# Placing tokens into expert slots: row one-hots replaced by row steps, undone by one product at the end

**Trace summary.** The page is one execution under the profiler, slowest core; times in us unless marked ns, Lnnn a source line. Parts: engine busy times, 40 slices in busy tenths (PEclk is TensorE's granted clock), DMA queues, the critical chain, the costliest instruction groups (busy, mean ns, idle before and its releaser), DMA issues. The chain is left out here.

```text
span 2877.4 us, 54562 instructions
## 1 busy us (share of the span) xinstructions
PE 2636.5 (92%) x17803; PEld 1099.0 (38%) x17803; DVE 2236.1 (78%) x4355; ACT 2197.9 (76%) x3178; POOL 687.2 (24%) x886
## 2 busy tenths in 40 slices
PE   5799999979999999999999999999999984999971
PEld 5499955512222222222222222222222262999641
DVE  6777768768888888888888888888888768777554
ACT  4644435579999999999999999999999955444320
POOL 2566667400000000000000000000000014666576
PEclk9999999989999999999999999999999985999986
DMA  6555545520010010010010010010000026555444
GB/s 185 152 172 171 167 132 151 137 46 5 3 26 5 3 26 5 3 26 5 3 26 5 3 26 5 3 27 3 3 8 29 3 91 190 163 170 170 128 126 121
DMA packets 132311, 195.62 MB, mean 68 GB/s; under 512 B 22566, under 2 KB 99558, under 8 KB 130694
## 3 DMA queue, kind: packets, MB, share of 16 engines
q1 hardware_dynamic: 104240, 116.85, 14.6%
q0 software_dynamic: 27648, 75.53, 9.5%
q10 hardware_dynamic: 192, 0.15, 0.0%
HBM read 124.80 MB, written 67.50 MB: 67 GB/s over the span
## 5 line engine op out<-in xcount | busy, mean ns | idle before, releaser
L1757 ACT ACTIVATE RB<-psS 128x1024 f32<-128x1024 f32 x1856 | 1701.9, 1489 | 3.3 <-PE psS L1677 3.2
L1723 PE MATMUL psO<-RB,values 128*32 128x512 f32 x7424 | 990.4, 606 | 0.1
L1677 PE MATMUL psS<-WE 51*128 51x512 f16 x3712 | 674.1, 386 | 35.9 <-SPq L1642 8.2
L1677 PEld LDWEIGHTS psS<-WE 51*128 51x128 f16 x3712 | 177.2, 92 | 1084.7 <-ACT RB L1757 1060.3
L1777 DVE TENSOR_SCALAR scaled<-psO 128x512 int32<-128x512 f32 x384 | 264.6, 689 | 167.3 <-PE psO L1677 163.1
L675 POOL DMA_INDIRECT xg<-xn_d,index x320 | 305.2, 954 | 176.5 <-issue 160.8
L701 PE MATMUL psH<-xgt,chosen 128*128 128x128 f32 x2560 | 342.6, 277 | 0.0
L701 PEld LDWEIGHTS psH<-xgt,chosen 128*128 128x128 f32 x2560 | 315.4, 194 | 0.8 <-issue 0.7
L788 ACT ACTIVATE gate<-psH 128x128 f32<-128x128 f32 x320 | 88.8, 278 | 248.8 <-PE psH L701 243.6
L1723 PEld LDWEIGHTS psO<-RB,values 128*32 128x32 f32 x7424 | 146.2, 108 | 251.7 <-issue 248.9
L710 PE MATMUL psO<-WE,hid 128*128 x640 | 191.0, 381 | 0.5 <-ACT ob L792 0.5
(11 more groups left out here) (249 smaller groups left out, 3220.0 us busy)
## 6 DMA issues: line engine op xcount, KB each, us to landing
pair_d<-ob SPq DMA_DIRECT2D x320, 128.0 KB, 1.9
WE<-part_d SPq DMA_DIRECT2D x84, 128.0 KB
xn_d<-ws SPq DMA_DIRECT2D x64, 128.0 KB, 1.7
WE<-in_W SPq DMA_DIRECT2D x2, 4096.0 KB, 24.0
part_d<-raw SPq DMA_DIRECT2D x32, 256.0 KB, 2.8
xg<-xn_d,index POOLq DMA_INDIRECT x320
RA<-in_x SPq DMA_DIRECT2D x8, 512.0 KB, 7.3
head_d<-sums SPq DMA_DIRECT2D x128, 32.0 KB, 1.7
```

The lines of the kernel that those rows point to most:

```text
L1677: return pe.matmul(ps, K[r][rows, kt * P:(kt + 1) * P], Q[r][rows, first:first + BLK], start=True, stop=True)
L1723: last = pe.matmul(psO[g % 2][32 * j:32 * (j + 1), :], values[:, r, j % 2, kt, :], weights, start=(kt == 0), stop=(kt == order(g)[-1]))
L1757: act.activation(probs[m % RING], psS[m % HELD][:, :], ACT.Exp, scale=SCALE).then_inc(sem("exped"), 1)
```

**Old kernel.**

| | us |
|---|---|
| median of 3 runs | 2879.14 (2876.77 to 2879.18) |
| the profiled execution: its span | 2877.4 |
| layer 0: first `at_tile` starts, `tok_f` (L639) starts | 78.30, 120.52 |
| layer 1: first `at_tile` starts, `tok_f` (L639) starts | 2398.16, 2439.20 |
| granted TensorE clock over the placement, layer 0, layer 1 (share of full) | 1.00, 0.50 |
| layer 0, 78.00 to 121.00: busy PE, DVE, ACT, POOL | 34.31, 39.27, 39.71, 23.06 |
| layer 1, 2395.50 to 2440.50: busy PE, DVE, ACT, POOL | 27.41, 40.37, 39.71, 23.59 |

**Reference program.**

```python
x = x + 0.5 * ffn(layernorm(x)); x = x + attn(layernorm(x)); x = x + 0.5 * ffn(layernorm(x))
# ffn, E = 32, TOP_K = 4, C = CAP_FACTOR * T * TOP_K // E
scores = softmax(xf @ Wg); weights, indices = top_k(scores, TOP_K)
for e in range(E):
    pos = jnp.nonzero(pair_expert == e, size=C, fill_value=P)[0]     # which (token, choice) pairs chose e
    tok = jnp.where(valid, pair_token[safe], 0)
    out = swiglu(xf[tok], W1[e], W2[e], W3[e]) * w[:, None]
    y = y.at[tok].add(out)
```

**Patch.** A row one-hot becomes a step: minus on the rows below `lo`, plus from `lo` on. GpSimd makes the step of k = 0 by one instruction with two operations (is_ge, subtract 0.5: plus or minus 0.5, made good by a doubled token number, `twice`), ScalarE the steps of k = 1, 2 and 3 by one Sign each; VectorE makes only `at_tile`. The sum of products in PSUM (`heaped`) then holds, in row q, the steps' sums. One matmul in fp32 at the end with the matrix `apart` (0.5 on the diagonal, -0.5 beside it, and one 0.5 in a corner) takes the difference of neighbouring rows, which gives back what the one-hots gave; VectorE copies the sum out of PSUM before it. The opening product that put an offset into the bank, and the closing product of zeros, are gone. The loops of VectorE, ScalarE and GpSimd, which ran on registers over pairs of tiles, are written out (TensorE's was before).

```diff
@@ gpsimd @@
-                pool.memset(units[:, :], 1.0).then_inc(sem("late_consts"), 1)
-                pool.memset(shares[:, :], float(T // 2 // P)).then_inc(sem("late_consts"), 1)
                 pool.iota(filler_i[:, :], pattern=[[1, NJ]], base=1, channel_multiplier=14).then_inc(sem("late_consts"), 1)
-                pool.memset(zeros[:, :], 0.0).then_inc(sem("late_consts"), 1)
-                pool.memset(zrow[:, :], 0.0).then_inc(sem("late_consts"), 1)
+                pool.memset(apart[:, :], 0.0).then_inc(sem("apart"), 1)
+                for n, (value, base_at) in enumerate(((0.5, 0), (-0.5, 1), (0.5, 1 - P))):
+                    pool.wait_ge(sem("apart"), n + 1)
+                    pool.affine_select(out=apart[:, :], in_=apart[:, :], compare_op=ALU.not_equal, fill=value,
+                                       base=base_at, pattern=[[-1, P]], channel_multiplier=1).then_inc(sem("apart"), 1)
...
                 pool.wait_ge(sem("lo_ready"), 1)
-                pool.sem_inc(sem("row_onehot"), 1)
-                with pool.Fori(0, NT // 2) as i:
-
-                    pool.wait_ge(sem("row_onehot"), i * 2 + 1)
-                    pool.tensor_copy(lo_now[:, :, :], lo_f[:, bass.ds(i * 2, 2), 0:1]).then_inc(sem("row_fetched"), 1)
-                    pool.wait_ge(sem("row_fetched"), i + 1)
-                    for w in range(2):
-
-                        pool.wait_ge(sem("placed"), i * (2 * TOPK) + (w * TOPK + 1))
-                        carried(pool, sem("seen_row"))
-                        pool.tensor_scalar(at_row[:, w * TOPK, :], iota_h[:, 0:P], lo_now[:, w, :], None,
-                                           ALU.is_equal).then_inc(sem("row_onehot"), 1)
+                for t in range(NT):
+                    if t >= 2:
+                        pool.wait_ge(sem("placed"), (t - 2) * TOPK + 1)
+                    pool.tensor_scalar(at_row[:, t % 2 * TOPK, :], iota_h[:, 0:P], lo_f[:, t, 0:1], 0.5,
+                                       ALU.is_ge, ALU.subtract).then_inc(sem("pool_steps"), 1)
@@ scalar @@
                 act.wait_ge(sem("lo_ready"), 1)
-                act.sem_inc(sem("act_onehot"), TOPK)
-                with act.Fori(0, NT // 2) as i:
-                    for w in range(2):
-                        for k in range(TOPK // 2):
-                            act.wait_ge(sem("act_onehot"), i * TOPK + (w * (TOPK // 2) + k + 1))
-                            act.activation(apart[:, w * (TOPK // 2) + k, :], iota_h[:, 0:P], ACT.Abs, bias=neg_lo[:, bass.ds(i * 2 + w, 1), k + TOPK // 2])\
-                               .then_inc(sem("apart"), 1)
-                        for k in range(TOPK // 2):
-                            b = w * TOPK + TOPK // 2 + k
-                            act.wait_ge(sem("apart"), i * TOPK + (w * (TOPK // 2) + k + 1))
-                            act.wait_ge(sem("placed"), i * (2 * TOPK) + (b + 1))
-                            carried(act, sem("seen_act"))
-                            act.activation(at_row[:, b, :], apart[:, w * (TOPK // 2) + k, :], ACT.Relu, scale=-1.0, bias=one[:, :])\
-                               .then_inc(sem("act_onehot"), 1)
+                for t in range(NT):
+                    for k in range(1, TOPK):
+                        if t >= 2:
+                            act.wait_ge(sem("placed"), (t - 2) * TOPK + (k + 1))
+                        act.activation(at_row[:, t % 2 * TOPK + k, :], midway[:, :], ACT.Sign, bias=neg_lo[:, t, k:k + 1])\
+                           .then_inc(sem("act_steps"), 1)
@@ tensor @@
-                pe.wait_ge(sem("late_consts"), 5)
-                pe.matmul(psI[:, 0:NJ], units[:, :], shares[:, :], start=True, stop=False)
-                pe.sem_inc(sem("placed"), 2 * TOPK)
                 for t in range(NT):
                     for k in range(TOPK):
                         b = t % 2 * TOPK + k
-                        pe.wait_ge(sem("onehot"), t * TOPK + (k + 1))
+                        pe.wait_ge(sem("tile_onehot"), t * TOPK + (k + 1))
                         if k == 0:
-                            pe.wait_ge(sem("row_onehot"), t + 2)
-                        elif k >= TOPK // 2:
-                            pe.wait_ge(sem("act_onehot"), t * (TOPK // 2) + (k - TOPK // 2) + 1 + TOPK)
-                        pe.matmul(psI[:, 0:NJ], at_row[:, b, :], at_tile[:, b, :],
-                                  start=False, stop=False, skip_group_check=True).then_inc(sem("placed"), 1)
-                pe.matmul(psI[:, 0:NJ], zeros[:, :], zrow[:, :], start=False, stop=True).then_inc(sem("all_placed"), 1)
+                            pe.wait_ge(sem("pool_steps"), t + 1)
+                        else:
+                            pe.wait_ge(sem("act_steps"), t * (TOPK - 1) + k)
+                        pe.matmul(psI[:, 0:NJ], at_row[:, b, :], at_tile[:, b, :], start=(t == 0 and k == 0),
+                                  stop=(t == NT - 1 and k == TOPK - 1)).then_inc(sem("placed"), 1)
+                pe.wait_ge(sem("apart"), 4)
+                pe.wait_ge(sem("heaped"), 1)
+                pe.matmul(psR[:, 0:NJ], apart[:, :], heaped[:, :], start=True, stop=True).then_inc(sem("all_placed"), 1)
@@ vector @@
+                        mark(v.tensor_scalar(midway[:, :], iota_i[:, 0:P], 0.5, None, ALU.add))
...
-                        mark(v.scalar_tensor_tensor(number[:, :], number[:, :], 0.0, number[:, :], ALU.is_ge, ALU.add))
+                        link(v.scalar_tensor_tensor(number[:, :], number[:, :], 0.0, number[:, :], ALU.is_ge, ALU.add))
+                        mark(v.tensor_scalar(twice[:, :], number[:, :], 2.0, None, ALU.mult))
...
-                with v.Fori(0, NT // 2) as i:
-                    for w in range(2):
-                        for k in range(TOPK):
-                            t, b = i * 2 + w, w * TOPK + k
-                            v.wait_ge(sem("placed"), i * (2 * TOPK) + (b + 1))
-                            if k == 1:
-                                v.tensor_scalar(at_row[:, b, :], iota_h[:, 0:P], lo_f[:, bass.ds(t, 1), k], None, ALU.is_equal)
-                            v.tensor_scalar(at_tile[:, b, :], iota_h[:, :], hi_f[:, bass.ds(t, 1), k], number[:, bass.ds(t, 1)],
-                                            ALU.is_equal, ALU.mult).then_inc(sem("onehot"), 1)
-
+                for t in range(NT):
+                    for k in range(TOPK):
+                        if t >= 2:
+                            v.wait_ge(sem("placed"), (t - 2) * TOPK + (k + 1))
+                        size = twice if k == 0 else number
+                        v.tensor_scalar(at_tile[:, t % 2 * TOPK + k, :], iota_h[:, :], hi_f[:, t, k:k + 1], size[:, t:t + 1],
+                                        ALU.is_equal, ALU.mult).then_inc(sem("tile_onehot"), 1)
+
+                v.wait_ge(sem("placed"), NT * TOPK)
+                v.tensor_copy(heaped[:, :], psI[:, 0:NJ]).then_inc(sem("heaped"), 1)
...
-                link(v.scalar_tensor_tensor(tok_f[:, :], psI[:, 0:NJ], float(T // 2), filler[:, :], ALU.is_equal, ALU.mult))
-                link(v.tensor_tensor(slot_token[:, 0:NJ], psI[:, 0:NJ], tok_f[:, :], ALU.add))
+                link(v.scalar_tensor_tensor(tok_f[:, :], psR[:, 0:NJ], 0.0, filler[:, :], ALU.is_equal, ALU.mult))
+                link(v.scalar_tensor_tensor(slot_token[:, 0:NJ], psR[:, 0:NJ], float(T // 2), tok_f[:, :], ALU.add, ALU.add))
```

More of the change, by code:

```diff
@@ L249, in route @@
         ones = sb(f"ones{L}", [P, P], BF16, c)
[L250 to L253, removed]
+        apart = sb(f"apart{L}", [P, P], F32, c)
+        heaped = sb(f"heaped{L}", [P, NJ], F32, c)
         filler_i = sb(f"filler_i{L}", [P, NJ], I32, c)
@@ L266, in route @@
         number = sb(f"number{L}", [P, NT], F32, c)
+        twice = sb(f"twice{L}", [P, NT], F32, c)
         pf = sb(f"pf{L}", [P, NT, TOPK], F32, c)
@@ L269, in route @@
         lo_f = sb(f"lo_f{L}", [P, NT, TOPK], F32, c)
-        lo_now = sb(f"lo_now{L}", [P, 2, 1], F32, c)
         hi_f = sb(f"hi_f{L}", [P, NT, TOPK], F32, c)
         neg_lo = sb(f"neg_lo{L}", [P, NT, TOPK], F32, c)
-        apart = sb(f"apart{L}", [P, TOPK, P], F16, c)
-        one = sb(f"one{L}", [P, 1], F32, c)
+        midway = sb(f"midway{L}", [P, P], F16, c)
         at_row = room[:, U * D:U * D + TOPK * P].bitcast(F16).rearrange("p (k q) -> p k q", k=2 * TOPK)
@@ L339, in _ @@
                 pool.memset(ones[:, :], 1.0)
-                pool.memset(one[:, :], 1.0)
                 pool.memset(earlier[:, :], 1.0).then_inc(sem("consts"), 1)
@@ L585, in _ @@
                         mark(v.tensor_copy(iota_h[:, :], iota_i[:, :]))
+                        mark(v.tensor_scalar(midway[:, :], iota_i[:, 0:P], 0.5, None, ALU.add))
                         mark(v.tensor_copy(number[:, :], number_i[:, :]))
                     if s == NT + LOGITS:
-                        v.wait_ge(sem("late_consts"), 3)
+                        v.wait_ge(sem("late_consts"), 1)
```

(3 more changed lines are left out.)

**Forecast.** The placement was taken to be on the path, with VectorE's four `at_tile` setting its new pace. Savings of 8.9 and 7.7 us made 16.6 together; 16 off the median gave 2863 us, between 2854 and 2872.

**Outcome.** Change in run time: -0.64%.

The changed kernel takes 2859.50 us (median of 4 runs, 2858.40 to 2861.14) against 2878.53 us before: the ratio is 0.9936, with a 95% interval from 0.9924 to 0.9948. That is 18.4 us by the ratio; 16 us had been forecast, and 2863 us between 2854 and 2872.

A forecast was written before the change was run, and what follows sets the result against it.

The forecast's parts named there:

- The placement is on the path, and what it loses comes off in full: Placement, both layers: nothing else runs beside it and `experts` waits for its end; 42.2 and 41.0 us before.
- VectorE and ScalarE set the old pace of 1.3 us a tile together: Placement before the change: both engines are busy for over nine tenths of it, 1.3 us a tile.
- Four `at_tile` 0.25 us apart set the new pace, 1.0 us a tile, 32 us: VectorE in the changed placement: four `at_tile` a tile remain and set the pace, 32 us a layer.
- an aside of the prediction: VectorE's loop: if its registers held up the 0.25 us between starts, written-out code is faster; no size given.
- ScalarE stays close behind at 0.9 us a tile: ScalarE in the changed placement: three instructions a tile for four, 0.30 us each, 29 us a layer.
- GpSimd's one step at 0.63 us stays below both: GpSimd in the changed placement: its step at 0.63 us stays below VectorE's and ScalarE's time a tile.
- The slower ending that was named: GpSimd's two operations take twice 0.63 us and set the pace: 44.7 us a layer, 2885 us in all; slower 0.03.
- The end grows by 0.9 us a layer: Placement's end: PSUM copy, fp32 product, its weights and signals come, the closing product goes; about 0.9 us more.
- The sum of about 33.3 us a layer: Whole placement after the change: about 33.3 us in each layer, from 42.2 and 41.0 us.

**Why the prediction was right.**

The gain was forecast as 16 us and came out as 18.4 us by the ratio of the runs (0.9936; medians 2859.5 and 2878.5 us), inside the range. Point by point:

- *The placement is on the path, and what it loses comes off in full.* Held. The two placements became 17.35 us shorter in the traces (42.22 to 32.75 and 41.04 to 33.16 us), the time 18.4 us; the difference is within what untouched stretches vary by from one kernel to another (2274.7 to 2277.6 us for the stretch between the placements). No other engine is at work beside it; DMA traffic is, for about the first 18 us of each placement, before and after alike.
- *VectorE and ScalarE set the old pace of 1.3 us a tile together.* Held in part: they took turns. In layer 0 VectorE came last before 126 of the 128 products; in layer 1 it was ScalarE, whose four instructions 0.315 us apart take 1.26 us a tile, and VectorE's last `at_tile` was ready 1.76 us before the last product began. The register loops belong to the old pace too. The main cause of the gain is that VectorE lost one instruction in five and its register loop at the same time (1.30 us a tile before in layer 0, 0.96 after), with ScalarE and GpSimd relieved enough to keep up. Put back alone into the changed kernel, the fifth VectorE instruction lengthens the two placements by 6.0 and 5.5 us, and VectorE's loop alone by 7.9 and 3.6 us. Done alone to the old kernel, written-out loops take 5.9 us off the placements (time 0.9976 of before) and steps in loops 5.2 us (0.9985), against 17.35 us for both.
- *Four `at_tile` 0.25 us apart set the new pace, 1.0 us a tile, 32 us.* Held, in part by luck: they are 0.241 and 0.245 us apart, 30.9 and 31.3 us from the first to the end of the last, and TensorE waits for them in 127 of 128 products. The estimate took its distance from starts within one tile, which leaves out the turns of the loop, and so priced written-out code without naming it as part of the gain; the same sum would have been made for a kernel that keeps its loops, whose placements took 40.65 and 37.39 us. That the loop held VectorE up was an aside of the prediction; the runs show it as a main term.
- *ScalarE stays close behind at 0.9 us a tile.* Held: its steps lay ready at least 0.48 us before their products. With only two Signs a tile the placement, up to the copy of the sums, was 0.2 and 0.8 us shorter, by more tiles of 0.93 us, which the changed kernel has as well.
- *GpSimd's one step at 0.63 us stays below both.* Mis-sized, though it stayed below: the step with two operations took 0.815 us in the changed kernel, and mostly lay ready 0.6 to 0.75 us before its product. The slower ending that was named, 1.37 us a tile by a step of twice 0.63 us, did not come about. But when the loops of ScalarE and GpSimd alone were put back, GpSimd took 1.07 us a tile in layer 0 and the placements were 4.3 and 5.1 us longer, so there was far less room on GpSimd than the prediction read from its 13.2 us of waiting.
- *The end grows by 0.9 us a layer.* Mis-sized: 1.25 us. The fp32 product was priced at 0.46 us and runs as two matmuls that take 0.87 us together. The 0.46 us was the mean of one matmul in the old trace, where 64 such products (32 tiles, two each) show as 128 matmuls, two for each product.

The sum of about 33.3 us a layer was met at 32.75 and 33.16 us because two errors nearly cancel. It left 1.3 us for the whole end behind the 32 us, less than the old end of 0.6 us and the 0.9 us more would make; measured, the end took 1.86 us from the last `at_tile` on, and the `at_tile` 30.9 and 31.3 us.

**What to carry to other kernels.**

When several engines feed one, price each of them for the new pace, from the distance between starts and with the turns of a loop counted in: an engine that waits a third of its time today can have no room once the pace is a quarter faster, as GpSimd had none with its loop. A register loop of short instructions (0.3 us) is worth writing out: here it cost VectorE an idle 0.32 us at each turn in layer 0 and register work before the instructions. And one part of such a change tried alone may show a third of the gain, as the other part still holds the same engine or the next engine stands close behind.

**What the runs showed of the hardware.**

- The turn of VectorE's loop left it idle for 0.32 us, 15 times, in layer 0 and for about 0.2 us in layer 1, in the same code (VectorE's loop alone on registers). The Trainium skill (Advanced Engine Details and Errata, Control Flow Timing) has a compare-and-branch at about 108 ns; the idle time measured here is two to three times that, and no run here shows the branch by itself. Why the two layers differ stays open: the granted clock of TensorE was 1.00 of full (2.4 GHz) in layer 0 and 0.50 (1.2 GHz) in layer 1, in all eight kernels, and no run varied it.
- The profile put those waits down to TensorE, since the semaphore's last event was TensorE's. With ScalarE and GpSimd written out they stayed, although the product named had started 2 us before; with VectorE written out as well they were gone.
- Written-out loops brought no visible cost of fetching instructions: no idle time is listed before any `at_tile`, and this line of the queues in the changed kernel's page has 88 packets where the kernel before has 85.

```profile
q14 instruction: 88, 0.72, 0.1%
```

- GpSimd's step grew from 628 to 815 ns in layer 0 with a second operation added. In the changed kernel with all three loops on registers it took 749 ns, so about 120 of the 187 ns come with the steps and the rest with the loops written out. VectorE's loop alone on registers gives 738 ns: without gaps in VectorE's work beside it, GpSimd's step takes longer. What VectorE does to it was not shown.
